# A decoder layer on one core: the order of the tasks on each engine

**Profiler page.** One profiled execution on the slowest core, in us unless ns is written; L12 is line 12 of the kernel. 1 busy time (PEld: TensorE's weight loads), 2 busy tenths in 40 slices (PEclk: granted clock), 3 DMA queues, 4 the chain that ended last, 5 costly groups with the idle time before them and its releaser, 6 DMA issues. The chain is left out here.

```text
span 1176.4 us, 21274 instructions
## 1 busy us (share of the span) xinstructions
PE 1033.3 (88%) x6434; PEld 766.2 (65%) x6466; DVE 976.7 (83%) x2345; ACT 882.5 (75%) x1590; POOL 681.3 (58%) x1209
## 2 busy tenths in 40 slices
PE   3558999999999999999998999999999999998774
PEld 2335666777766676777776676677776766667551
DVE  2765899899899999899898999999899899985443
ACT  4254678788887888888887788888888777886645
POOL 4355666666666666566566766666566666654300
PEclk7777999999999999999999999999999999996986
DMA  7001011111011111111011111111001111100000
GB/s 222 18 4 24 23 24 32 33 34 31 6 33 34 33 33 32 33 33 33 6 31 34 33 33 32 33 33 34 22 15 34 34 32 33 32 15 13 12 10 18
DMA packets 83110, 36.91 MB, mean 31 GB/s; under 512 B 54837, under 2 KB 82485, under 8 KB 82997
## 3 DMA queue, kind: packets, MB, share of 16 engines
q1 hardware_dynamic: 82997, 35.56, 11.4%
HBM read 24.62 MB, written 8.39 MB: 28 GB/s over the span
## 5 line engine op out<-in xcount | busy, mean ns | idle before, releaser
L506 POOL TENSOR_TENSOR mneg<-zeros,mv 128x2 f32<-128x2 f32 x96 | 18.7, 195 | 260.9 <-DVE mv L1127 260.9
L957 PEld LDWEIGHTS pb<-v_blk,p_t 128*128 128x128 f32 (+1 forms) x1280 | 151.3, 195 | 9.7 <-ACT p_t L716 9.7
L957 PE MATMUL pb<-v_blk,p_t 128*128 128x51 f32 (+2 forms) x1280 | 154.6, 278 | 2.1 <-ACT p_t L716 2.1
L687 ACT ACTIVATE gate_silu<-pg,gate_scale 128x512 f32<-128x512 f32 x128 | 87.9, 687 | 57.8 <-PE pg L1001 56.3
L716 ACT ACTIVATE p_t<-pb 128x512 f32<-128x512 f32 x160 | 90.9, 589 | 43.5 <-PE pb L937 25.2
L1310 DVE TENSOR_REDUCE m_pad<-pb 128x4 bf16<-128x308 f32 x256 | 114.2, 468 | 11.1 <-PE pb L912 11.0
L1249 DVE TENSOR_TENSOR hid<-gate_silu,pu 128x512 f32<-128x512 f32 x128 | 87.7, 685 | 24.4 <-PE pu L1001 21.2
L629 ACT ACT_TABLE_LOAD x74 | 94.9, 1283 | 1.3
L1135 DVE SCALAR_TENSOR_TENSOR mix<-dx,vec,x_t 128x256 f32<-128x256 f32 x192 | 86.9, 511 | 5.4 <-POOL dx L569 5.4
L862 PE MATMUL pk<-mix,w_sb 128*128 128x256 f32 x256 | 73.9, 417 | 19.7 <-DVE mix L1135 8.0
L576 POOL TENSOR_TENSOR den_cur<-e_cur,bb 128x512 f32<-128x512 f32 x32 | 37.8, 1180 | 89.4 <-DVE bb L1191 88.7
(11 more groups left out here) (180 smaller groups left out, 2984.6 us busy)
## 6 DMA issues: line engine op xcount, KB each, us to landing
x_t<-xt SPq DMA_DIRECT2D x32, 256.0 KB, 2.7
x_tok<-x SPq DMA_DIRECT2D x32, 256.0 KB, 3.1
out<-outb SPq DMA_DIRECT2D x32, 256.0 KB, 3.4
ctx_t<-ctxt SPq DMA_DIRECT2D x32, 77.0 KB, 3.1
w_sb<-wts SPq DMA_DIRECT2D x8, 256.0 KB, 7.2
v_blk<-v_sb SPq DMA_DIRECT2D x128, 9.6 KB
hid<-wg SPq DMA_DIRECT2D x1, 1024.0 KB, 7.3
hid_int<-wu SPq DMA_DIRECT2D x1, 1024.0 KB, 9.4
```

What stands on the lines that cost most here:

```text
L687: sc.activation(gate_silu[:, u % 2, :], pg[:, :], ACT.Silu, scale=gate_scale[:, u // 2:u // 2 + 1]).then_inc(sil_ready, 1)
L957: last = mm(pb[j][:, c0:c0 + NHEAD[n] * VW], p_t[0:k, q, s, j * P:(j + 1) * P], v_blk[p][0:k, g, n, 0:NHEAD[n] * VW], start=q == 0 and s == 0,
```

**Old kernel.**

| what | us |
|---|---|
| median of 3 runs | 1168.77 (1167.14 to 1173.68) |
| the profiled execution | 1178.08 |
| its span | 1176.4 |
| PE busy | 1033.3 (88%) |
| DVE busy | 976.7 (83%) |
| ACT busy | 882.5 (75%) |
| POOL busy | 681.3 (58%) |

**Reference program.**

```python
x = _layernorm(x + rwkv(x))                  # time mix, three projections, a scan over tokens, Wo
x = _layernorm(x + cross_attention(x, ctx))  # 16 heads of 16, 77 context rows, q and k RMS-normed and rotated
x = _layernorm(x + ffn(x))                   # ternary weights, activations rounded to 8 bits, 256 -> 1024 -> 256
```

**Change tried.** Every engine but SP gets its tasks in another order. No instruction, wait or buffer is added, removed or altered. Some lines only move from the start of a list to the end of the one before, with the item's index lowered by one (POOL `q_mean`, eight tasks of PE, two of DVE); the order in the cycle stays as it was there. What differs in the cycle:

```diff
 POOL
                 if s[3]: k_scale(s[3][0])
+                if s[2]: rwkv_newton(s[2][0])
                 if s[2]: rwkv_scaled(s[2][0])
-                if s[2]: rwkv_newton(s[2][0])
 ACT
                 if s[0]: weight(s[0][0], 2)
+                if s[3]: apply_attention(s[3][0], s[3][1])
                 if s[0]: weight(s[0][0], 0)
-                if s[3]: apply_attention(s[3][0], s[3][1])
                 tables("silu_and_others")
 PE
+                if s[4]: attention_transpose(s[4][0])
                 if s[3]: keys_transpose(s[3][0])
-                if s[4]: attention_transpose(s[4][0])
...
+                if s[5]: down(s[5][0], 0)
                 if s[2]: rwkv_out(s[2][0], 0)
-                if s[5]: down(s[5][0], 0)
                 if s[2]: rwkv_out(s[2][0], 1)
                 if s[3]: score(s[3][0], s[3][1], 0)
+                if s[1]: rwkv_in(s[1][0], 1, 0)
                 if s[3]: score(s[3][0], s[3][1], 1)
-                if s[1]: rwkv_in(s[1][0], 1, 0)
-                if s[5]: down(s[5][0], 1)
                 if s[1]: rwkv_in(s[1][0], 1, 1)
                 if s[1]: rwkv_in(s[1][0], 2, 0)
+                if s[5]: down(s[5][0], 1)
+                if s[3]: score(s[3][0], s[3][1], 2)
                 if s[1]: rwkv_in(s[1][0], 2, 1)
                 if s[4]: x2_transpose(s[4][0])
-                if s[3]: score(s[3][0], s[3][1], 2)
+                if s[3]: score(s[3][0], s[3][1], 3)
                 if s[2]: x1_transpose(s[2][0], s[2][1])
-                if s[3]: score(s[3][0], s[3][1], 3)
 DVE
-                if s[4]: maxima(s[4][0], 3)
-                if s[5]: ffn_gate(s[5][0], 0)
                 if s[4]: maxima(s[4][0], 4)
                 if s[4]: maxima(s[4][0], 5)
+                if s[4]: maxima(s[4][0], 6)
                 if s[2]: rwkv_v(s[2][0])
-                if s[4]: maxima(s[4][0], 6)
                 if s[4]: maxima(s[4][0], 7)
...
-                if s[3]: q_scaled(s[3][0])
+                if s[3]: k_squares(s[3][0])
                 if s[5]: ffn_hidden_max(s[5][0], 1)
-                if s[3]: k_squares(s[3][0])
+                if s[2]: rwkv_den2(s[2][0])
                 if s[5]: ffn_scale(s[5][0], 0)
-                if s[2]: rwkv_den2(s[2][0])
                 if s[5]: ffn_scale(s[5][0], 1)
                 if s[2]: rwkv_state_v(s[2][0])
+                if s[3]: q_scaled(s[3][0])
...
+                if s[1]: rwkv_mix(s[1][0], s[1][1], 2)
                 if s[1]: rwkv_exponent(s[1][0], 0)
-                if s[1]: rwkv_mix(s[1][0], s[1][1], 2)
...
+                if s[2]: ln_stats(0, s[2][0])
                 if s[3]: maxima(s[3][0], 0)
-                if s[2]: ln_stats(0, s[2][0])
...
                 if s[1]: rwkv_state_1(s[1][0])
+                if s[3]: maxima(s[3][0], 2)
                 if s[5]: ln_stats(2, s[5][0])
+                if s[3]: maxima(s[3][0], 3)
+                if s[4]: ffn_gate(s[4][0], 0)
+                if s[5]: ln_aggregate(2, s[5][0])
                 if s[1]: rwkv_current(s[1][0])
-                if s[3]: maxima(s[3][0], 2)
-                if s[5]: ln_aggregate(2, s[5][0])
```

More of the change, by code:

```diff
@@ L595, in body @@
             def body(s):
+                if s[3]: q_mean(s[3][0])
                 if s[3]: q_newton(s[3][0])
@@ L610, in body @@
                 if s[2]: q_rope(s[2][0])
-                if s[2]: q_mean(s[2][0])
             schedule(pool, body, 5, warm)
@@ L1027, in body @@
             def body(s):
[L1029 to L1036, removed]
                 if s[4]: attend(s[4][0], s[4][1], s[4][2], 1, 2)
@@ L1080, in body @@
                 if s[0]: rwkv_in(s[0][0], 0, 1)
+                if s[3]: attend(s[3][0], s[3][1], s[3][2], 0, 0)
+                if s[3]: attend(s[3][0], s[3][1], s[3][2], 0, 1)
+                if s[3]: attend(s[3][0], s[3][1], s[3][2], 1, 0)
+                if s[3]: attend(s[3][0], s[3][1], s[3][2], 0, 2)
+                if s[3]: attend(s[3][0], s[3][1], s[3][2], 1, 1)
+                if s[3]: attend(s[3][0], s[3][1], s[3][2], 0, 3)
+                if s[2]: q_transpose(s[2][0])
+                if s[3]: attend(s[3][0], s[3][1], s[3][2], 0, 4)
             schedule(pe, body, 5, warm)
```

**Estimate beforehand.** A ring of PE's and DVE's parts, 32.60 us a step, bounds the kernel. -0.01 + 0.18 = +0.17 a step, taken as +0.15, times 28 is +4.2 us on 1168.77: 1173.0, range 1168 to 1178 (with rivals 1160 to 1192).

**Outcome.** The kernel now needs 0.89% less time.

| kernel | median us | range | runs |
|---|---|---|---|
| before | 1172.57 | 1167.14 to 1177.43 | 18 |
| after | 1162.66 | 1157.22 to 1167.70 | 18 |

The ratio is 0.9911, with a 95% interval of 0.9894 to 0.9927: faster by 0.9%, some 10 us. The forecast was 1173, slightly slower or no change: +4.2 us on a median of 1168.77 from three runs. Over 18 runs the kernel before has 1172.57, so the changes are what can be compared: +4.2 forecast, -9.9 measured. In size that is near the rival "the gain stays" (-11.5 us); its mechanism gives about half of it, as the steps will show.

The account below looks back on a forecast made before the run.

Parts of the forecast that it names:

- the gain stays: Rival: the chain over ACT's table load has unseen slack, 0.41 us a step survive, 11.5 us in all, 1157; chance 0.18.
- The ring: PE's part (13.97 us, maxima's transpose to last attend) and DVE's (18.57, on to the eighth maxima) set the 32.60 us period.
- The first place: d_old on DVE no longer waits for POOL: up to 0.75 us a step, of which PE's attention projection leaves 0.41.
- The way in: POOL's kms gets in at DVE's wait between the clips and down_scale, behind den, at the latest at the scan's end.
- POOL is starved longer: Rival: kms ends with qr, 0.25 us later than today; a step +0.81 us, 23 us in all, 1191; chance 0.17.
- The second place, ACT: e_new behind the norm of attention adds 0.59 us; xq_t comes +0.18, score 4 +0.08, and the 0.41 us are gone.
- The third place, ev: With ev gone from between maxima 5 and maxima 6, DVE idles 0.18 us a step waiting for score 6.
- Sum of a step: The places added over one step: -0.01 + 0.18 = +0.17 us, taken as +0.15.
- The clock: Rivals: the 1.0 us lump comes in every step, 1189, chance 0.05; or never, 1165, chance 0.04.
- eight lumps: Some 8 delays of 1.0 us over 28 periods, from the clock falling mostly to 1.2 GHz; kept unchanged in the forecast.

Follow-up runs that it names:

- e1: Kernel before with only DVE's part of the change (k's sums of squares first, den ahead of the clips, q's scaling behind the scan): ratio 0.9806 to before.
- e3: Kernel after with DVE's part of the change undone: ratio 1.0085 to before.
- e11: e1 with ev moved behind all eight maxima and one FFN product on DVE: ratio 0.9812 to before.
- e2: Kernel before with only PE's new order, the whole list of PE as in the kernel after: ratio 0.999 to before.
- e10: e1 with d_cur moved ahead of the attention residual on DVE: ratio 0.982 to before.
- e8: Kernel before with only the scaling of q (qr) moved behind the scan aa on DVE: ratio 0.9842 to before.
- e9: Kernel before with only den moved ahead of the two clips on DVE: ratio 0.9868 to before.
- e5: Kernel after with ACT's part undone, e_new again ahead of the norm of attention: ratio 0.9897 to before.
- e4: Kernel before with only ACT's part, the norm of attention ahead of e_new: ratio 1.0116 to before.

**Why the prediction was wrong.**

**The ring** was right in the main. e1, e3, e11 each moved the period as work or waiting left or entered DVE's part of it, and e2 left it nearly alone. e10 shows its limit: inside DVE's part another chain, over PE and ACT, can be the one that binds.

**The first place** was right in what it does: kms short, d_old 0.62 us, attention_residual waiting 0.26 us for PE (about 0.3 forecast), 0.4 us gained there (699.90 less 187.14 is 512.76, against 513.16). The way in was wrong: not the clips and the wait behind them but the moment of kms's issue, as e8 and e9 show. That kms came out short was luck, then. The rival "POOL is starved longer" did not come: qr stands behind the scan, but kms is done long before, at 690.14, when scan aa has not begun.

**The second place, ACT, is the first step that failed.** The prediction had 0.59 us more ahead of the table load, and so +0.18 at the norm of x1 and at xq_t and +0.08 at the first gate product and score 4, which was to eat the whole 0.41. On the scale of before, with what was forecast:

| | before | forecast | measured |
|---|---|---|---|
| norm of attention | 516.97 | 516.56 | 516.57 |
| table load | 518.08 | 518.26 | 518.20 |
| norm of x1 | 519.42 | 519.60 | 519.49 |
| xq_t | 520.59 | 520.77 | 520.49 |
| first gate product | 521.66 | 521.52 | 521.44 |
| score 4 | 524.46 | 524.54 | 524.25 |
| score 6 | 525.50 | 525.49 | 525.12 |

The start of the norm was met to 0.01 us. Two things behind it were false.

The larger one is where the gate product stood in the kernel before. The prediction has PE come to it about 521.44 and so reads its own 521.52 as 0.08 late. This row of PE, which it doesn't show, has it 0.22 later:

```profile
521.66 0.38 PE L1001 MATMUL pg<-wg_q,xq_t 128*128 128x512 bf16 x1
```

In the kernel before, x1's transposes waited for rneg, which is DVE's work, and a score stood between them and the gate product. With the score gone from there, 521.52 would have been 0.14 us earlier than before. So with the prediction's own delay on ACT this place would still have left a gain at score 4, and not a loss.

The other is "follow one another without a gap". From the start of the norm of x1 to xq_t it was 1.17 us before and is 1.00 us now. In the kernel before, xq_t did not start on ACT's account. It copies what PE transposes from x_int, and these rows of PE and DVE, not read for the prediction, show it:

```profile
520.15 0.40 PE L978 MATMUL pt<-identh,x_int 128*128 128x128 f16 x4
520.39 0.30 PE L912 MATMUL pb<-k_blk,q_t 128*128 128x308 bf16 x1
```

```profile
508.61 0.26 DVE L1317 RECIPROCAL rden<-pb 128x16 f32<-128x16 f32 x1 [0.62 <-PE pb L957]
...
519.48 0.62 DVE L1239 TENSOR_SCALAR x_int<-x,x_scale 128x256 f32<-128x256 f32 x2
```

x_int ends at 520.10, the transposes at 520.15 + 0.40 = 520.55, and xq_t starts at 520.59. This chain runs over DVE, and all of it came 0.4 us earlier by the first place: x_int begins at 706.24 less 187.14, 519.10, the transposes at 519.90. So slack was there, 0.17 us between the norm of x1 and xq_t, besides 0.11 from a shorter e_new (0.61 in place of 0.68) and a shorter way from the table load to the norm of x1 (1.29 in place of 1.34). Together 0.28 us: +0.18 became -0.10.

With that xq_t, which ends at 708.29, is no longer what the gate product waits for. In the kernel after it starts 0.29 us later, right behind x1's transposes (707.78 + 0.66):

```profile
708.58 0.38 PE L1001 MATMUL pg<-wg_q,xq_t 128*128 128x512 bf16 x1
```

The transposes waited 0.22 us for the norm of x1. So ACT's order is felt there, and in e5 that wait is gone. Of the 0.29 us by which score 4 was missed, 0.22 are the gate product's place before and 0.08 the slack of xq_t, as far as x1's transposes let it through. From the gate product to score 4 it is 2.80 us before and 2.81 now.

e5 says the same from the other side: with e_new in front again only 0.07 us a step come back. e4 says that there is a price where nothing else comes earlier, 0.15 us in the steps that can be compared, also far from 0.59.

**The third place, ev,** was right in kind. Three maxima take 1.36 us here in one group, and 0.39 + 0.39 + 0.47 = 1.25 without a wait, so DVE loses 0.11 us before maxima 6, not 0.18. The wait before maxima 4 is about 0.05 us, not 0.4.

Sum of a step: maxima 4 starts at 711.73 less 187.14, 524.59, and 0.32 us earlier than before, where the prediction had 0.01; ev takes back 0.11 of it, where it had 0.18. That makes -0.21 where +0.17 was worked out, some 10 us in 28 steps.

**The clock is the second step that failed.** The forecast kept the eight lumps as they were and gave 0.04 to a rival in which they never come. In the profile of the kernel after, that rival is what came: no fall among the 27 steps, some 6 us that the sum had at nothing. Its count was off as well: of the lumps of before six were the clock, and the one at 626 us, 1.3 us, was not.

What moves the falls shows in the table. The four kernels in which kms or kab is held for some 2 us and d_old still collides (before, e2, e3, e4) have 6 to 11, the ten others none. All 32 falls set in during PE's wait ahead of the transposes of the hidden values or within 0.4 us behind it; 31 times that wait is the one before the first half, 0.43 to 0.64 us. In the ten others PE has no wait over 0.15 us ahead of either half: in the kernel after the first starts at 695.55, right behind the attends, where the kernel before had 0.43 us of idle PE. Idle time of this length alone is not enough. The kernel before has it in nearly every step and the fall in six of 27, 0.83 us ahead of the transpose of the maxima brought no fall in any step, and in the kernel after 0.36 us of it stand 1 us later, ahead of o_n's transposes, with none either. That this gap is the reason was not tested by itself; no kernel changes the gap alone.

**What to carry to other kernels.**

Where two engines form a ring, cut what stands on it, and ask of each wait behind it which of the inputs came last. A row without an idle note is not proof that an engine was late by itself: a copy that starts 0.04 us behind a transpose on another engine was waiting for it. Before a forecast calls something late, take its time in the kernel before from a row, not from a sum. When a short instruction of POOL lasts ten times its minimum, look at what DVE starts within 0.1 us of its issue, and move that by one place before anything else. And when one order of tasks changes how long another engine is held, as in e4, compare steps of one kind, not the median of all.

**What the runs showed of the hardware.**

A POOL instruction can be held for as long as DVE goes on with instructions on two SBUF inputs and small ones between. In the kernel before, on POOL and on DVE:

```profile
502.09 0.73 POOL L543 TENSOR_TENSOR kab<-ka,kb 77x256 f32<-77x256 f32 x1
502.82 2.15 POOL L487 TENSOR_TENSOR kms<-kss,rms_eps 77x16 f32<-77x16 f32 x1
```

```profile
502.91 0.68 DVE L1208 SCALAR_TENSOR_TENSOR den<-rneg,den_cur 128x512 f32<-128x512 f32 x1
...
503.71 1.25 DVE L1200 TENSOR_TENSOR_SCAN aa<-e_old,ev 128x256 f32<-128x256 f32 x2
```

kms is issued 0.09 us ahead of den and ends with the scan, 2.15 us later. In e4 kab is issued 0.13 us ahead of den and takes 2.70 us, though it usually needs 0.72. Issued while den already runs or waits (kernel after, e8, e9), kms ends with den, at 0.62 to 0.67 us. By the Trainium skill, page SBUF — State Buffer, section Who interferes with whom, the one that issues first has the ports for the whole instruction. The other way is measured here: the one that was issued just ahead loses, and loses again at each of the boundaries that follow. That holds where DVE goes from the instruction ahead straight to den, as in all the rows above: over the fourteen profiles 111 of 116 such kab and kms, issued 0.08 to 0.13 us ahead of den, took 1.3 us or more. A kab issued 0.30 us ahead, in e8, was not held. And where DVE had been idle ahead of den, for 0.12 us or more, the POOL instruction had its way in all 93 cases in which a kab was issued 0.07 to 0.14 us ahead: it took 0.72 us, and den the longer time. One of them, in e11, on POOL and on DVE:

```profile
649.77 0.72 POOL L543 TENSOR_TENSOR kab<-ka,kb 77x256 f32<-77x256 f32 x1
```

```profile
649.88 1.17 DVE L1208 SCALAR_TENSOR_TENSOR den<-rneg,den_cur 128x512 f32<-128x512 f32 x1
```

So the distance of the two starts in the profile does not decide by itself; why the idle time matters was not tested. Once, at 634.95 in the kernel before, a kab issued 0.13 us ahead of den was held by den alone (1.40 us), so the rule by which it is let in stays open.
